# A fused eight-batch transformer kernel on one Trainium2 core: down products of the experts with exchanged operands and a sum turned on TensorE, row maxima finished sooner, a subtraction of the query and key parts started later, and one gram product in two parts

## The chip, the cores and the metric

One core of a Trainium2 chip runs the whole program. The metric is the device time of one execution in microseconds, the median of several. The engines are TensorE (PE: matrix products, and PEld: its weight loads), VectorE (DVE), ScalarE (ACT), GpSimd (POOL) and SyncE (SP, which issues DMAs); each runs its own instruction list in order and waits for the others on semaphores. TensorE writes to PSUM banks only; GpSimd works here on SBUF only.

## The reference, cut to what matters

Eight batches of 256 tokens with 128 features go through four residual layers. The change touches the fourth (the experts), and the order of steps of the others.

```python
x = x + xattn0(layernorm(x), ctx)   # 16 heads of 8, sliding window of 128 keys, softmax
x = x + ffn0(layernorm(x))          # quantised linear 128->512, depthwise conv of 3, silu, quantised linear back
x = x + xattn1(layernorm(x), ctx)   # 16 heads of 64, no softmax: scores @ v
x = x + moe(layernorm(x))
# moe: 16 experts of 64 (4 chosen by groups), plus a shared one of 128
g = einsum('nh,ehm->enm', x, w_gate); u = einsum('nh,ehm->enm', x, w_up)
inter = silu(g) * u
y_e = einsum('enm,emh->enh', inter, w_down)
y = einsum('ne,enh->nh', combine, y_e) + shared
```

## The kernel before

The program is written engine by engine; a list of calls for each engine sets its order, and a semaphore for each kind of value (`have(engine, name, batch, k)` waits for it) sets what waits for what. A Python function `iteration(t)` on each engine is one pass; passes 1 to 7 run, most of them inside a hardware loop. In pass `t` the first attention and the first half of the quantised layer work for batch `t`, the second half of the quantised layer, the second attention and the experts for batch `t - 1`, and the projections and row maxima of the first attention for batch `t + 1`. A last stage, `final_experts`, does the experts of batch 7.

Names that the text below uses:

- `gate_up(b, c)`, chunk c of 9: TensorE multiplies the tokens x4T with two weights of 128 columns, giving gate and up in PSUM bank `R[c % 3]` (two M banks and F0). ScalarE makes `ga` (silu), VectorE's `gate_by_up` (L1737, inter<-ga,M or ga,F) multiplies, counting `m_b`; GpSimd's `weigh` (L543) multiplies chunks 0 to 7 by the combine weights `cbs`, counting `m_c`.
- `down(b, c)` (L1173): for each half t of the tokens a product with the stationary operand `inter[:, c, half]` and the moving operand `md[:, c, :]`, added up in bank Y, which is F1. `finish(b)` (L1743) adds x3 and writes y; SP's `store` sends it out.
- `row_unit(b, k)` ("scores k"): 16 small products (L949) after one that lays the mask; `row_max` (L1516) takes the maxima of each; `max_rows` (L957) transposes them all on TensorE, `max_parts` (L1523, L1525) makes two bf16 parts `nhl`, and SP's `spread_max` copies these into Q, for which the key products `key_pair(b, 0)` (L969, L975) wait.
- `ffn_in` (L1014 int transposed, L1018 the scales), `ffn_up` (L1031), `ffn_take` (L1578, hs), `ffn_mid` (L658, ScalarE's middle tap), `ffn_conv` (L1585, L1589, the other two taps, hc), `ffn_tanh` (L665), `ffn_silu` (L1596), `ffn_turn` (L1040), `ffn_quant2` (L1602 am, L1605 cl, L1607, L1608, L1612 s), `ffn_scale` (L1047), `ffn_out` (L671 q2b), `ffn_round2` (L1618 th, L1624 int), `ffn_down` (L1056), `add2` (L1633, x2).
- `proj` (L625) leaves a bf16 part and the value `qk`; `split_rem` (L518, GpSimd, rem) subtracts, `split_mid` (L631, ScalarE) rounds the rest, `split_low` (L522, GpSimd) subtracts again; SP keeps each part in DRAM and spreads it to Q and K.
- `gram_values(b, k)`, k = 0 to 3 (L1077, L1082), `route` (L1119, x4T), `logits` (L1125), ScalarE's `logits` (L700, lth), VectorE's `route` (from L1683, sc).
- `front` and `front_apply` (L1483, L1486, L1491): the layer norm of batch `t + 2`.

`ffn_in` of batch t waits for all nine `m_b` of batch t - 1, as it writes to F0, which gate and up chunks 2, 5 and 8 use.

Of the kernel before, what the change touches and what calls it, by code (L numbers as in the profile page):

```python
# [21 lines left out]
P = 128  # L22
# [52 lines left out]
         "gu_ps": MC, "cb_ps": EC // 2, "cb_sb": EC // 2, "g_silu": MC, "m_b": MC, "m_c": EC, "y_ps": 1, "out_sb": 1}  # L75
# [4 lines left out]
def layers_kernel(nc, a, out):  # L80
    ctx = ExitStack()
    with ctx:
# [127 lines left out]
        inter = sb("inter", [P, MC, S])  # L210
        y = sb("y", [P, T, P])
# [124 lines left out]
        def _(sp):  # L336
# [65 lines left out]
            def iteration(t, nxt=True, nxt2=True, stage2=True):  # L402
                if nxt:
                    spread_parts(t + 1)
                if nxt2:
                    load_x(t + 2)
                    load_ctxT(t + 2)
                if nxt:
                    load_ctx(t + 1)
                if nxt:  # L410
                    spread_max(t + 1)
                if stage2:
                    store(t - 1)
# [30 lines left out]
            iteration(B - 1, nxt=False, nxt2=False)  # L444
            store(B - 1)
# [4 lines left out]
        def _(pool):  # L450
# [64 lines left out]
            def split_rem(b):  # L515

                have(pool, "qk_sb", b)
                pool.tensor_tensor(rem[:, :, :], qk[:, :, :], parts[:, 0, :, :], ALU.subtract).then_inc(sem["split_r"], 1)  # L518
# [94 lines left out]
        def _(act):  # L613
# [122 lines left out]

            def last_moe(b, n):
                experts(b, 0)
                ffn_in(n)
                ffn_mid(n, 0)  # L740
                ffn_mid(n, 1)
                experts(b, 1)
                ffn_tanh(n, 0)
                experts(b, 2)
                ffn_tanh(n, 1)
                for c in range(3, 7):
                    experts(b, c)
# [65 lines left out]
            def iteration(t, stage1=True, stage2=True, nxt=True):  # L813
                if stage1 and stage2:
                    ffn_in(t - 1)
                    ffn_mid(t - 1, 0)
                if nxt:
                    front(t + 1)
# [11 lines left out]
                if stage1:  # L830
                    exps(t, 4, 6)
                if nxt:
                    split_mid(t + 1)
                if stage1 and stage2:
                    ffn_out(t - 1)
# [65 lines left out]
        def _(pe):  # L901
# [166 lines left out]
            def gram_values(b, k):  # L1068

                if k == 0:  # L1070
                    have(pe, "g_sb", b)
                    have(pe, "x2", b - 1)
                if k >= 2:
                    have(pe, "p_sb", b, k - 2)
                bank = F[1 - k % 2]
                if k < 2:
                    last = pe.matmul(bank[:, :], G[:, :], WkT[:, 4 * P * k:4 * P * k + 4 * P], start=True, stop=True)  # L1077
                else:
                    for i in range(4):
# [4 lines left out]
                last.then_inc(sem["p_ps"], 1)  # L1084
# [92 lines left out]

            def experts(b, rows, up):
# [19 lines left out]
                down(b, 0)  # L1198
                combine(b, 2)
                scores(5)  # L1200
                down(b, 1)
                gate_up(b, 7)
                down(b, 2)
                combine(b, 3)
                down(b, 3)
                scores(6)
                gate_up(b, 8)
                down(b, 4)
                scores(7)
                down(b, 5)  # L1210
                down(b, 6)
                if up is not None:
                    ffn_in(up)
                if rows is not None:
                    max_rows(rows)
                down(b, 7)
# [3 lines left out]
                down(b, 8)  # L1220
# [116 lines left out]
            def iteration(t, stage1=True, stage2=True, nxt=True):  # L1337
# [6 lines left out]
                if stage1:  # L1344
                    key_pair(t, 0)
                if stage2:
# [124 lines left out]
        def _(dve):  # L1471
# [273 lines left out]

            made = []
# [104 lines left out]
            def iteration(t, stage1=True, stage2=True, nxt=True, nxt2=True, second=False):  # L1851
# [5 lines left out]
                if stage1 and stage2:  # L1857
                    ffn_conv(t - 1, 0)
                    ffn_conv(t - 1, 1)
                    ffn_silu(t - 1, 0)  # L1860
# [25 lines left out]
                elif stage2:  # L1886
# [9 lines left out]
                    for c in range(AHEAD, MC):  # L1896
# [3 lines left out]
                        if nxt2 and c == MC - 2:  # L1900
                            front_apply(t + 2)
# [144 lines left out]
```

## Time and profile before

| | |
|---|---|
| median of 3 runs | 399.45 us (398.69 to 401.64) |
| the profiled execution | 399.75 us, its span 398.0 us |
| TensorE busy | 347.3 us, 87% of the span |
| VectorE busy | 309.0 us, 78% |
| ScalarE busy | 194.7 us, 49% |
| GpSimd busy | 115.7 us, 29% |
| TensorE clock granted | 0.957 of full speed over the span, 1.00 from 109 us to 323 us |
| chain that ended last | PE 41%, DVE 33%, issue 11%, ACT 5% |

The span runs from the first to the last instruction. A timeline row gives the start in us, the time from the first start to the last end of the merged instructions, the engine, line and operation, the tiles written and read, and how many; in brackets how long the engine had been idle and which engine's row ended that. Rows of one engine overlap by some hundredths of a us, as an instruction starts before the one ahead of it has drained, so the distance of two starts tells what an instruction takes of its engine.

### The profile page before, as it was taken

Reading aid. Unit: us, or ns where it says so; the run is one execution under the profiler, and the core shown is the slowest. Engines: PE = TensorE matmul, PEld = TensorE weight load, DVE = VectorE, ACT = ScalarE, POOL = GpSimd, SP = SyncE. Lnnn points to the kernel's source line nnn. Section 1 sums busy time; section 2 is a strip of 40 time slices with the busy share of each in tenths; the row PEclk is TensorE's granted clock in tenths of the full one; section 3 lists DMA queues with packets and bytes.
Section 4 is the critical chain, followed back from the end, with each engine's and each line's share of the span. In section 5 each row is a group of like instructions: output and inputs, shape, how many; then the busy total and the mean of one; then the engine's idle time right before and its main releaser. Section 6 shows DMA issues by size and latency. Waiting matters only on the chain.

```text
span 398.0 us, 14334 instructions
## 1 busy us (share of the span) xinstructions
PE 347.3 (87%) x5508; PEld 268.8 (68%) x5508; DVE 309.0 (78%) x1037; ACT 194.7 (49%) x400; POOL 115.7 (29%) x184
## 2 busy tenths in 40 slices
PE   1859898899989999999989998999999998895896
PEld 1736575666777677766877686767776677664675
DVE  6826958977987799869986898779877888697563
ACT  5513522843584338643674349434854465352232
POOL 3701613221612251333323061216032410203403
PEclk9975896999999999999999999999999999997889
DMA  6663156131013200320012100410040000000000
GB/s 185 198 134 112 30 118 198 30 105 41 2 30 91 71 2 15 92 61 15 15 48 81 40 0 28 115 40 0 19 114 23 1 16 3 2 2 0 2 13 14
DMA packets 21851, 20.95 MB, mean 53 GB/s; under 512 B 4408, under 2 KB 19000, under 8 KB 21816
## 3 DMA queue, kind: packets, MB, share of 16 engines
q1 hardware_dynamic: 20920, 17.56, 15.7%
q10 hardware_dynamic: 896, 2.92, 2.8%
q8 instruction: 22, 0.36, 0.4%
q14 instruction: 13, 0.11, 0.1%
HBM read 16.09 MB, written 4.24 MB: 51 GB/s over the span
## 4 chain that ended last, share of the span: by engine, by line
PE 41%; DVE 33%; issue 11%; ACT 5%; DVEq 3%; DMA 3%; POOL 3%; ACTq 1%; SPq 0%; POOLq 0%
PE F L1173 7%; DVE hc L1585 3%; PE A L949 3%; DVE hc L1589 3%; DVE am L1602 2%; PE M L1138 2%; DVE l_xn_s L1491 2%; PE F L1138 2%; PE M L1139 2%; PE M L994 2%; PE F L1139 2%; DVE hs L1578 2%; PE F L1077 2%; PE F L1082 2%; DVE hc L1596 1%
## 5 line engine op out<-in xcount | busy, mean ns | idle before, releaser
L543 POOL TENSOR_TENSOR inter<-inter,cbs 128x256 f32<-128x256 f32 x56 | 39.4, 728 | 78.1 <-ACT cbs L718 74.7
L1173 PE MATMUL F<-md_s,inter 128*128 128x128 f32 x288 | 46.3, 293 | 1.2 <-POOL inter L551 1.1
L1516 DVE TENSOR_REDUCE mx<-A 128x4 f32<-128x384 f32 x64 | 35.0, 550 | 12.1 <-PE A L949 12.1
L1173 PEld LDWEIGHTS F<-md_s,inter 128*128 128x128 f32 x288 | 40.0, 200 | 6.2 <-POOL inter L543 2.2
L639 ACT ACTIVATE PT<-A 128x512 f32<-128x512 f32 x64 | 34.5, 591 | 7.4 <-PE A L975 6.8
L707 ACT ACTIVATE ga<-M 128x256 f32<-128x256 f32 x48 | 18.3, 382 | 38.2 <-PE M L1139 37.2
L1138 PE MATMUL M<-x4T,mg_s 128*128 128x256 f32 x96 | 32.2, 418 | 0.0
L504 POOL TENSOR_TENSOR l_ve_s<-l_mv_s,eps 128x2 f32<-128x2 f32 x32 | 6.3, 198 | 88.6 <-DVE l_mv_s L1486 88.5
L518 POOL TENSOR_TENSOR rem<-qk,parts_s 128x512 f32<-128x512 f32 x8 | 9.3, 1162 | 75.3 <-ACT qk L625 75.3
L1491 DVE TENSOR_SCALAR l_xn_s<-x_s,l_mv_s,l_rs_s 128x128 f32<-128x128 f32 x62 | 26.2, 464 | 6.2 <-POOL l_rs_s L507 6.2
L1139 PE MATMUL M<-x4T,mu_s 128*128 128x256 f32 x96 | 29.4, 389 | 0.0
L949 PEld LDWEIGHTS A<-K,Q 48*32 48x32 bf16 x1024 | 13.7, 96 | 15.8 <-issue 15.4
L949 PE MATMUL A<-K,Q 48*32 48x96 bf16 x1024 | 23.9, 215 | 0.0
L507 POOL TENSOR_TENSOR l_rs_s<-l_ve_s,mhalf 128x2 f32<-128x2 f32 x32 | 22.3, 698 | 3.3 <-POOL l_ve_s L504 1.4
L658 ACT ACTIVATE hc<-hs,columns_s 128x256 f32<-128x256 f32 x32 | 17.2, 591 | 7.2 <-DVE hs L1578 7.2
L1139 PEld LDWEIGHTS M<-x4T,mu_s 128*128 128x128 f32 x96 | 18.8, 196 | 2.7
L1737 DVE TENSOR_TENSOR inter<-ga,M 128x256 f32<-128x256 f32 x48 | 19.8, 413 | 1.0 <-ACT ga L707 0.9
L969 PE MATMUL A<-identb,mask_t 64*128 64x512 bf16 x64 | 13.7, 401 | 5.5 <-DMA Q<-nhl 3.9
L1093 PE MATMUL M<-Z_s,Wq_s 128*128 128x128 f32 x112 | 18.5, 292 | 0.0
L1138 PEld LDWEIGHTS M<-x4T,mg_s 128*128 128x128 f32 x96 | 15.9, 197 | 2.6 <-DVE inter L1737 0.4
L718 ACT ACTIVATE cbs<-M 128x512 f32<-128x512 f32 x16 | 9.6, 597 | 16.3 <-PE M L1159 16.3
L1082 PE MATMUL F<-BV,GK 128*64 128x128 f32 x256 | 17.5, 279 | 0.0
(299 smaller groups left out, 875.3 us busy)
## 6 DMA issues: line engine op xcount, KB each, us to landing
Q<-qd SPq DMA_DIRECT2D x48, 64.0 KB, 2.5
K<-kd SPq DMA_DIRECT2D x38, 80.0 KB, 2.6
qd<-parts_s SPq DMA_DIRECT2D x24, 64.0 KB, 1.5
kd<-parts_s SPq DMA_DIRECT2D x24, 64.0 KB, 1.6
x_s<-in_x SPq DMA_DIRECT2D x8, 128.0 KB, 2.2
ctxT_s<-in_ctxT SPq DMA_DIRECT2D x8, 128.0 KB, 2.1
ctxn<-in_ctx SPq DMA_DIRECT2D x8, 128.0 KB, 2.3
ctx_all<-in_ctxT SPq DMA_DIRECT2D x1, 1024.0 KB, 6.9
```

Source lines behind the costliest of these rows:

```text
L507: pool.tensor_tensor(lrs[p][:, :], lve[p][:, :], mhalf[:, :], ALU.pow).then_inc(sem[p + "_rs"], 1)
L543: pool.tensor_tensor(inter[:, c, :], inter[:, c, :], cbs[:, c % 4, :], ALU.mult)\
L639: nc.scalar.activation(PT[:, n % 2, 8 * (k % 2):8 * (k % 2) + 8, :].rearrange("p h q -> p (h q)"), A[k % 2][:, :], ACT.Exp).then_inc(sem[" ...
L949: tile = pe.matmul(bank[QT * j:QT * j + QT, KT * h:KT * h + KT], Q[r0:r0 + ROWS, HG * j4 + h, q0:q0 + QT], K[r0:r0 + ROWS, HG * j4 + h, q0 ...
L1082: last = pe.matmul(bank[D1 * odd:D1 * odd + D1, P * i:P * i + P], GK[:, D1 * h:D1 * h + D1], BV[:, h, :], start=True, stop=True, skip_grou ...
L1093: pe.matmul(bank[:, 0:P], Wq[:, c, :], Z[:, c, :], start=(c == 0), stop=False)
L1138: pe.matmul(bank[:, 0:S], mg[:, c, :], x4T[:, :], start=True, stop=True)
L1139: pe.matmul(bank[:, S:2 * S], mu[:, c, :], x4T[:, :], start=True, stop=True)\
L1173: last = pe.matmul(Y[:, P * t:P * t + P], inter[:, c, P * t:P * t + P], md[:, c, :], start=(c == 0 and t == 0), stop=(c == end), skip_grou ...
L1491: v.tensor_scalar(xn[p][:, t, :], src[:, t, :], lmv[p][:, t, 0:1], lrs[p][:, t:t + 1], ALU.subtract, ALU.mult).then_inc(sem[p + "_xn"], 1)
L1516: v.tensor_reduce(mx[:, HG * hg:HG * hg + HG, t], A[(k + 1) % 2][:, 0:HG * KT] .rearrange("p (h c) -> p h c", c=KT), AX.X, ALU.max).then_i ...
L1737: v.tensor_tensor(inter[:, c, :], ga[:, c % RING, :], R[c % RING][:, S:2 * S], ALU.mult)\
```

## The change

The nine down chunks of passes 1 to 6 become one product each: the weights `md[:, c, :]` are stationary and all 256 columns of `inter[:, c, :]` move, so bank Y holds the sum with features in the partitions. One pass later ScalarE copies it to `yT`, TensorE transposes its two halves back into Y, and VectorE's `finish_turned` adds x3, now between the convolution and silu. The store goes out a pass later. At the end of a pass `max_rows` stands before the last three down chunks, VectorE takes row maximum 7 ahead of the layer norm of batch t + 2, and makes the parts of the maxima ahead of gate product 8. GpSimd's `split_rem` waits for the scale s of the batch that the quantised layer works on, and ScalarE's `ffn_out` goes ahead of `split_mid`. Gram values 3 is split into two halves around `route`. `final_experts` and `last_experts` keep the old form of `down`.

```diff
@@ sync @@
+                if not isinstance(t, int) or t >= 2:
+                    store(t - 2)
                 if nxt2:
                     load_x(t + 2)
...
-                if stage2:
-                    store(t - 1)
@@ gpsimd @@
             def split_rem(b):
 
                 have(pool, "qk_sb", b)
+                have(pool, "q2_s", b - 2)
@@ scalar @@
+            def turned_sum(b):
+                have(act, "y_ps", b)
+                nc.scalar.activation(yT[:, :], Y[:, 0:S], ACT.Copy).then_inc(sem["yT_sb"], 1)
...
                     ffn_mid(t - 1, 0)
+                if not isinstance(t, int) or t >= 2:
+                    turned_sum(t - 2)
                 if nxt:
                     front(t + 1)
@@ tensor @@
                     have(pe, "h_sb", b, t)
+                    if t == 1 and not last_batch(b):
+                        have(pe, "out_sb", b - 1)
...
+            def down_turned(b, c):
+
+                if c < EC:
+                    have(pe, "m_c", b, c)
+                else:
+                    have(pe, "m_b", b)
+                ins = pe.matmul(Y[:, 0:S], md[:, c, :], inter[:, c, :], start=(c == 0), stop=(c == MC - 1))
+                if c == MC - 1:
+                    ins.then_inc(sem["y_ps"], 1)
+
+            def turn_sum(b):
+                have(pe, "yT_sb", b)
+                for t in range(T):
+                    last = pe.transpose(Y[:, P * t:P * t + P], yT[:, P * t:P * t + P], ident[:, :])
+                last.then_inc(sem["yt_ps"], 1)
...
                     key_pair(t, 0)
+                if not isinstance(t, int) or t >= 2:
+                    turn_sum(t - 2)
                 if stage2:
                     mix(t - 1, 4, 6)
...
                     gram_values(t, 2)
+                    gram_values(t, 3, 0, 2)
                 if stage2:
                     route(t - 1)
                 if stage1:
-                    gram_values(t, 3)
+                    gram_values(t, 3, 2, 4)
@@ vector @@
+            def finish_turned(b):
+                have(dve, "yt_ps", b)
+                v.tensor_tensor(y[:, :, :], Y[:, 0:S].rearrange("p (t d) -> p t d", t=T), x3[:, :, :], ALU.add)\
+                    .then_inc(sem["out_sb"], 1)
...
-                        if nxt2 and c == MC - 2:
-                            front_apply(t + 2)
...
                 if nxt:
+                    row_max(t + 1, MC - 2)
+                if nxt2:
+                    front_apply(t + 2)
+                if nxt:
                     max_parts(t + 1)
-                if nxt:
+                    gate_by_up(t - 1, MC - 1)
                     ffn_take(t, 0)
                     ffn_take(t, 1)
-                if stage2 and nxt:
-                    finish(t - 1)
+                if nxt:
+                    have(dve, "out_st", t - 2)
```

VectorE at the end of a pass and the start of the next, in the loop: mx is a row maximum, inter a gate product, l_xn the layer norm of batch t + 2, y the output. Before:

```order
L1516 TENSOR_REDUCE mx<-A 128x4
...
L1491 TENSOR_SCALAR l_xn_s<-x_s,l_mv_s,l_rs_s 128x128 x2
...
L1737 TENSOR_TENSOR inter<-ga,F 128x256
...
L1516 TENSOR_REDUCE mx<-A 128x4
...
L1523 TENSOR_SCALAR nhl<-A 32x128
L1525 SCALAR_TENSOR_TENSOR nhl<-A,nhl 32x128
L1578 TENSOR_TENSOR hs<-F,q1b 128x2x256
L1578 TENSOR_TENSOR hs<-M,q1b 128x2x256
...
L1743 TENSOR_TENSOR y<-F,x_s 128x256
```

and in the changed kernel, to silu:

```order
L1547 TENSOR_REDUCE mx<-A 128x4
...
L1547 TENSOR_REDUCE mx<-A 128x4
...
L1522 TENSOR_SCALAR l_xn_s<-x_s,l_mv_s,l_rs_s 128x128 x2
...
L1554 TENSOR_SCALAR nhl<-A 32x128
L1556 SCALAR_TENSOR_TENSOR nhl<-A,nhl 32x128
...
L1768 TENSOR_TENSOR inter<-ga,F 128x256
L1609 TENSOR_TENSOR hs<-F,q1b 128x2x256
L1609 TENSOR_TENSOR hs<-M,q1b 128x2x256
...
L1779 TENSOR_TENSOR y<-F,x_s 128x256
L1627 SCALAR_TENSOR_TENSOR hc<-th_s,hc 128x512 x2
```

The last gate product moved behind the maxima, and y behind the convolution.

TensorE over the same end of a pass: L1173 (before) and L1196 (after) are down chunks, A<-ident,mx the transpose of the maxima, F<-identb,int and M<-ident,iv are `ffn_in`. Before:

```order
L1173 MATMUL F<-md_s,inter 128x128 x2
...
L1173 MATMUL F<-md_s,inter 128x128 x2
...
L1014 MATMUL F<-identb,int 128x128 x2
L1018 MATMUL M<-ident,iv 128x128 x2
...
L957 MATMUL A<-ident,mx 32x128
...
L1173 MATMUL F<-md_s,inter 128x128 x2
```

and in the changed kernel:

```order
L1196 MATMUL F<-inter,md_s 128x256
...
L966 MATMUL A<-ident,mx 32x128
...
L1196 MATMUL F<-inter,md_s 128x256
...
L1023 MATMUL F<-identb,int 128x128 x2
L1027 MATMUL M<-ident,iv 128x128 x2
...
L1196 MATMUL F<-inter,md_s 128x256
```

The transpose of the maxima moved ahead of one down chunk and of `ffn_in`.

ScalarE in the middle of a pass: PT are the exps, parts_s<-rem is `split_mid`, q2b is `ffn_out`. Before:

```order
L639 ACTIVATE PT<-A 128x512 x2
L631 ACTIVATE parts_s<-rem 128x512
L671 ACTIVATE q2b<-F 128x256
L115 REGISTER_ALU
L639 ACTIVATE PT<-A 128x512 x2
```

and in the changed kernel:

```order
L642 ACTIVATE PT<-A 128x512 x2
L674 ACTIVATE q2b<-F 128x256
L634 ACTIVATE parts_s<-rem 128x512
L115 REGISTER_ALU
L642 ACTIVATE PT<-A 128x512 x2
```

`split_mid` moved behind `ffn_out`, next to exps 6 and 7.

## Rows read from the trace of the kernel before

**Rows 1.** The page, busy time, share of the span and instructions of each engine

```profile
PE 347.3 (87%) x5508; PEld 268.8 (68%) x5508; DVE 309.0 (78%) x1037; ACT 194.7 (49%) x400; POOL 115.7 (29%) x184
```

**Rows 2.** Timeline of VectorE, behind silu, pass 3 to 4

```profile
208.92 0.61 DVE L1633 SCALAR_TENSOR_TENSOR x_s<-F,iv,x1k_s 128x128 f32<-128x128 f32 x2 [0.49 <-PE F L1056]
...
246.46 0.82 DVE L1605 TENSOR_TENSOR cl<-am,least 128x2 f32<-128x2 f32 x1
...
250.24 0.75 DVE L1624 TENSOR_SCALAR int<-th_s 128x512 bf16<-128x512 f32 x2
251.49 0.61 DVE L1633 SCALAR_TENSOR_TENSOR x_s<-F,iv,x1k_s 128x128 f32<-128x128 f32 x2 [0.49 <-PE F L1056]
```

**Rows 3.** Timeline of VectorE at the handover between two passes

```profile
234.84 0.55 DVE L1516 TENSOR_REDUCE mx<-A 128x4 f32<-128x384 f32 x1
235.31 0.75 DVE L1491 TENSOR_SCALAR l_xn_s<-x_s,l_mv_s,l_rs_s 128x128 f32<-128x128 f32 x2
235.99 0.41 DVE L1737 TENSOR_TENSOR inter<-ga,F 128x256 f32<-128x256 f32 x1
...
237.48 0.28 DVE L1523 TENSOR_SCALAR nhl<-A 32x128 bf16<-32x128 f32 x1 [0.62 <-PE A L957]
...
238.15 0.69 DVE L1578 TENSOR_TENSOR hs<-F,q1b 128x512 f32<-128x512 f32 x1
...
239.35 0.42 DVE L1743 TENSOR_TENSOR y<-F,x_s 128x256 f32<-128x256 f32 x1
...
242.85 1.47 DVE L1596 SCALAR_TENSOR_TENSOR hc<-th_s,hc 128x512 f32<-128x512 f32 x2
```

**Rows 4.** Timeline of TensorE at the same handover

```profile
235.12 0.35 PE L949 MATMUL A<-K,Q 48*32 48x96 bf16 x16
...
236.45 0.29 PE L1014 MATMUL F<-identb,int 128*128 128x128 bf16 x2
...
237.63 0.38 PE L1031 MATMUL F<-q1T,w1q 128*128 128x256 bf16 x2
...
240.44 0.39 PE L969 MATMUL A<-identb,mask_t 64*128 64x512 bf16 x2 [0.65 <-DMA Q<-nhl]
```

**Rows 5.** Timeline of ScalarE, from the handover to exps 6 and 7

```profile
239.88 0.36 ACT L617 ACTIVATE xnT<-M 128x256 f32<-128x256 f32 x1
...
242.96 0.63 ACT L665 ACTIVATE th_s<-hc 128x512 f32<-128x512 f32 x1 [0.17 <-DVE hc L1589]
...
249.04 1.09 ACT L639 ACTIVATE PT<-A 128x512 f32<-128x512 f32 x2 [0.18 <-PE A L975]
```

**Rows 6.** Single lines of VectorE: duration ns min/median/max, first and last start

```profile
L1605 DVE TENSOR_TENSOR cl<-am,least x8: 160/821/957, 76.0 to 359.5; 128x2 f32<-128x2 f32 x8
...
L1618 DVE TENSOR_TENSOR th_s<-hc,q2b x16: 678/684/819, 78.5 to 363.0; 128x512 f32<-128x512 f32 x16
...
L1570 DVE TENSOR_SCALAR int<-big x8: 293/507/720, 62.1 to 347.5; 128x256 bf16<-128x256 f32 x8
```

**Rows 7.** Chain that ended last, product rows: start, us of its own, what

```profile
230.57 0.64 PE F L1173 x4
...
231.65 0.43 PE M L1139 x2
232.08 0.45 PE F L1173 x4
```

**Rows 8.** Timeline of GpSimd, the two subtractions

```profile
246.10 1.16 POOL L518 TENSOR_TENSOR rem<-qk,parts_s 128x512 f32<-128x512 f32 x1 [10.38 <-ACT qk L625]
248.01 1.16 POOL L522 TENSOR_TENSOR parts_s<-rem,parts_s 128x512 bf16<-128x512 f32 x1 [0.74 <-ACT parts_s L631]
```

**Rows 9.** Timeline of TensorE at gram values 3

```profile
216.93 0.44 PE L1119 MATMUL M<-ident,l_xn_s 128*128 128x128 f32 x2 [0.68 <-DVE l_xn_s L1491]
217.29 1.09 PE L1082 MATMUL F<-BV,GK 128*64 128x128 f32 x16
```

**Rows 10.** Timeline of VectorE, the start of its `route`

```profile
219.28 0.19 DVE L1683 SCALAR_TENSOR_TENSOR sc<-lth,gbh 128x32 f32<-128x32 f32 x1 [1.68 <-ACT lth L700]
```

More of the change, by code:

```diff
@@ L74 @@
          "lg_ps": 1, "lg_th": 1, "gate": 21, "cT_ps": 1, "cT_sb": 1,
-         "gu_ps": MC, "cb_ps": EC // 2, "cb_sb": EC // 2, "g_silu": MC, "m_b": MC, "m_c": EC, "y_ps": 1, "out_sb": 1}
+         "gu_ps": MC, "cb_ps": EC // 2, "cb_sb": EC // 2, "g_silu": MC, "m_b": MC, "m_c": EC, "y_ps": 1, "yT_sb": 1, "yt_ps": 1, "out_sb": 1}
 for _p in ("l1", "l2", "l3", "l4"):
@@ L210, in layers_kernel @@
         inter = sb("inter", [P, MC, S])
+        yT = sb("yT", [P, S])
         y = sb("y", [P, T, P])
@@ L400, in _, with iteration @@
             keep_pad()
-            def iteration(t, nxt=True, nxt2=True, stage2=True):
+            def iteration(t, nxt=True, nxt2=True):
                 if nxt:
                     spread_parts(t + 1)
+                if not isinstance(t, int) or t >= 2:
+                    store(t - 2)
                 if nxt2:
@@ L444, in _ @@
             iteration(B - 1, nxt=False, nxt2=False)
+            store(B - 2)
             store(B - 1)
@@ L831, in iteration @@
                     exps(t, 4, 6)
+                if stage1 and stage2:
+                    ffn_out(t - 1)
                 if nxt:
                     split_mid(t + 1)
-                if stage1 and stage2:
-                    ffn_out(t - 1)
                 if stage1:
@@ L1066, in gram, with gram_values @@
                 last.then_inc(sem["g_ps"], 1)
-            def gram_values(b, k):
+            def gram_values(b, k, first=0, last_pair=4):
                 if k == 0:
@@ L1072, in gram_values @@
                     have(pe, "x2", b - 1)
-                if k >= 2:
+                if k >= 2 and first == 0:
                     have(pe, "p_sb", b, k - 2)
@@ L1078, in gram_values @@
                 else:
-                    for i in range(4):
+                    for i in range(first, last_pair):
                         for odd in range(2):
@@ L1083, in gram_values @@
                                              BV[:, h, :], start=True, stop=True, skip_group_check=True)
-                last.then_inc(sem["p_ps"], 1)
+                if last_pair == 4:
+                    last.then_inc(sem["p_ps"], 1)
             def mix(b, first, last):
@@ L1197, in experts @@
                 gate_up(b, 6)
-                down(b, 0)
+                down_turned(b, 0)
                 combine(b, 2)
                 scores(5)
-                down(b, 1)
+                down_turned(b, 1)
                 gate_up(b, 7)
-                down(b, 2)
+                down_turned(b, 2)
                 combine(b, 3)
-                down(b, 3)
+                down_turned(b, 3)
                 scores(6)
                 gate_up(b, 8)
-                down(b, 4)
+                down_turned(b, 4)
                 scores(7)
-                down(b, 5)
-                down(b, 6)
+                down_turned(b, 5)
+                if rows is not None:
+                    max_rows(rows)
+                down_turned(b, 6)
                 if up is not None:
                     ffn_in(up)
-                if rows is not None:
-                    max_rows(rows)
-                down(b, 7)
+                down_turned(b, 7)
                 if up is not None:
@@ L1219, in experts @@
                     ffn_up(up, 1)
-                down(b, 8)
+                down_turned(b, 8)
             def last_experts(b, n):
@@ L1859, in iteration @@
                     ffn_conv(t - 1, 1)
+                if not isinstance(t, int) or t >= 2:
+                    finish_turned(t - 2)
+                if stage1 and stage2:
                     ffn_silu(t - 1, 0)
@@ L1895, in iteration @@
                         norm_apply("l2", x1, t)
-                    for c in range(AHEAD, MC):
+                    for c in range(AHEAD, MC - 1):
                         gate_by_up(t - 1, c)
```

## The prediction

> **What bounds the kernel now.** I read the page first: TensorE is busy for 87% of the span and VectorE for 78%, every other engine for under half [rows 1]. Neither is full, so the order of waits decides. The work is a loop over eight batches; the same row comes back every 42.57 us (the add that makes x2, at 208.92 and 251.49 [rows 2]), so one pass of the loop, from 208.92 to 251.49, is worth reading closely, and a stall there is paid six times (passes 1 to 6; pass 7 lacks the next batch).
>
> Then the timeline of each engine at the handover between passes. VectorE runs without a gap up to the last row maximum, waits 0.62 us for TensorE's transpose of the maxima (L957), makes the two parts of the maxima (nhl), rescales h (hs), adds the output (`finish`, y, a row of 0.42 us of which 0.33 are its own and the rest lies under the next) and goes on to the convolution (hc) and silu [rows 3]. TensorE is just as tight there: it starts `ffn_in` (L1014) at 236.45, right behind the product of two down chunks, and 0.05 us after the last gate product on VectorE ends (235.99 + 0.41) [rows 3, 4]. So two chains meet within 0.1 us: gate product 8 to `ffn_in` to `ffn_up` (237.63 + 0.38 = 238.01) to hs, and maxima to nhl to hs at 238.15. The gap that TensorE shows (0.65 us at 240.44, for the DMA of the maxima [rows 4]) ends a chain that nobody later waits for: exps and tanh follow on ScalarE, but tanh of the second half starts at 242.96 on VectorE's convolution, not on ScalarE's queue [rows 5].
>
> Behind the handover VectorE's chain goes on: silu, TensorE's transposes, the maxima am, the small steps cl to s, then th and int, then x2. The cl step takes 0.82 us in the median and 0.16 at the least, for 128x2 numbers [rows 6].
>
> **The change, part by part.** All positions below are on this pass's clock.
>
> *Down products with exchanged operands.* Nine chunks, each now one product of 256 columns in place of two of 128. The pair takes 0.45 us, one 256-column product of the same type 0.43 [rows 7]. That is 0.02 us, 0.18 per pass and about 1 us in all, if it all lay on the path; only five of the nine stand ahead of the point that decides (scores 7), so I count 0.07 us per pass there and inside the terms below. The loads of weights fall by half, but the rows show them hidden, since a pair with twice the loads takes only 0.02 us more. The Trainium skill's page "TensorE: Matmul & The Clock Gate", section "Back-to-back issue gap", says on the other hand that in a real stream both the load and the product set the spacing (81 ns at 128 columns in place of 53 ns); by that rule the pair would give back a third of its time. The trace doesn't agree with that here (0.45 against 0.43 us); it is a rival below.
>
> *The turned sum.* ScalarE copies Y to yT (like xnT, 0.36 us [rows 5], of which I count 0.26 as its own and the rest as overlap) between the first two `ffn_mid` and xnT, TensorE transposes it twice in a place where it has time, VectorE's `finish` moves from ahead of the convolution to behind it. On VectorE this takes 0.33 us off the way to the convolution and puts it where silu waited for tanh.
>
> *Sooner maxima (term A, the handover).* VectorE's order is now row maximum 6, row maximum 7, l1 apply, nhl, nhl, gate product 8, hs. Row maximum 7 needs scores 7, whose last row ends at 235.12 + 0.35 = 235.47 [rows 4], 0.07 sooner by the products: start 235.44. Then 0.47 us for it (0.55 in the row, less the overlap with the next, as 234.84 to 235.31), 0.53 for the two l1 rows (0.68 here from the first's start to the gate product's, 0.15 of it under a GpSimd row that is over by then), twice about 0.33 for nhl [rows 3]: gate product 8 starts at about 237.10 and ends at 237.51, where it ended at 236.40. `ffn_in` on TensorE waits for all nine gate products, since its bank F0 is the last one's. So it starts at 237.55 in place of 236.45, and TensorE stands idle for about 0.9 us. From there 1.49 us to hs, by the same rows as before less the transpose of the maxima, which no longer stands between (238.01 + 0.04 - 236.45 - 0.11): 239.04 in place of 238.15, which is 0.9 later. Without `finish` the convolution could start 0.33 sooner, but now it waits for ScalarE's `ffn_mid` (hs end 239.73, first mid end 240.37): its four pairs end at 243.75, finish takes until 244.0, silu runs to 245.30. Before, silu ended at 242.85 + 1.47 = 244.32 [rows 3]. **A = +1.0 us** for each of six handovers. Bounds: -0.3 (the handover costs nothing and only the moved finish counts) and +1.3 (yT's full 0.36 us and a wait of tanh behind exps come on top). What is late next is the key product's exps, which start about 1.1 us later than now and are still in time for the values.
>
> *Later subtraction (term B).* GpSimd's rem (246.10, 1.16 us [rows 8]) now waits for s. VectorE's cl at 246.46 ends at 247.28, when rem ends (247.26): it is held for as long as rem runs, and where it isn't it takes 0.16 [rows 2, 6]. **B = -0.65 us**, six times. The Trainium skill's page "SBUF — State Buffer", section "Who interferes with whom", gives the rule: a VectorE instruction with two SBUF inputs, or in a two-port mode, and a GpSimd one that reads SBUF exclude each other for a whole instruction. The trace agrees (0.82 for 0.16). Read against this change, it says that term C below is to be paid.
>
> *What the later subtraction pushes (term C).* s now ends at 247.68 + 1.0 - 0.65 = 248.03, so rem runs 248.05 to 249.21. ScalarE's copy of it (split_mid, 0.63 us, now behind q2b) stands in front of exps 6 and 7: they start at 249.78 for 249.04 [rows 5], +0.74. And GpSimd's second subtraction (split_low, 1.16 us) is ready at 249.92, where th (249.23 to about 250.5) and int run on VectorE. Before, it ran 248.01 to 249.17 [rows 8] and met only the start of th, which took 0.82 us for 0.68 [rows 6]. Now it falls between th and int. int is a TENSOR_SCALAR like L1570, which takes 0.29 us alone and 0.72 under a GpSimd row [rows 6]. Both th (1.2 us), the subtraction (1.16) and both int (0.33 + 0.42) come one behind another: last int ends at 249.23 + 1.2 + 1.16 + 0.75 = 252.34, against 250.24 + 0.75 = 250.99 [rows 2]. x2 moves by 1.35 us, of which A and B explain 0.35. **C = +1.0 us**, six times. If the subtraction comes late enough to pass behind int, C is what ScalarE's order leaves, 0.74 - 0.35 = +0.4. That is the lower bound; 1.3 (it holds both th as well as int) the upper. I take 1.0, since cl, th and L1570 all were held by a GpSimd row that they met.
>
> *Gram values in two parts (term D).* TensorE stands 0.68 us ahead of `route` (216.93), then does gram values 3 whole (217.29, 1.09 us) ahead of the logits [rows 9]. With half of it in the gap, 0.52 us of it no longer stand between, and the logits can start at 217.9, when x4T is there. Z and lth on ScalarE follow at once. VectorE's sc waits 1.68 us for lth now [rows 10] and starts 0.49 us sooner: 0.52 less the 0.03 by which x4T comes after the half product. **D = -0.49 us**, seven times. Bounds: 0 and -0.6.
>
> *Smaller edits.* The store leaves one pass later, behind the spreads on SP's queue; the x and ctx loads stand behind it, but their first use (l1 statistics of batch t+2) is 8 us later. The spreads of the low part start 2 us later, and I put their landing 3 us ahead of scores 0. Both at nothing; gone is that cover if the parts come later by over 3 us.
>
> **The sum.** 6 x 1.0 - 6 x 0.65 + 6 x 1.0 - 7 x 0.49 = 6.0 - 3.9 + 6.0 - 3.4 = +4.7 us. Against the profiled execution's own 399.75 us (its span is 398.0, 1.75 lie around it) that is 404.4; the median of the three runs, 399.45, lies 0.3 under it, so **404.1 us**. A difference of over 1% is about what a measurement of this kernel can tell from none.
>
> **Rivals.**
> 1. *The handover is absorbed (faster).* For it: VectorE had 0.62 us of idle time and TensorE 0.65 for the DMA of the maxima, both of which end here. It decides if gate product 8 ends before TensorE is through with down 6 (about 236.5), so that `ffn_in` isn't held. Then A is -0.3 and C is at 0.4: 6 x (-0.3 - 0.65 + 0.4) - 3.4 = -6.7, 392.7; with C at 1.0 it is 396.3, middle 394.5. Against it: the four rows put ahead of the gate product are worth 1.1 us, and no row between is idle. Chance 0.17.
> 2. *The second subtraction does not stop VectorE.* GpSimd's row gets in behind int, or th and int are past. C = 0.4: 4.7 - 3.6 = +1.1, 400.5. For it: before, th lost only 0.14 us to an overlap of 0.27. Against: the rows of cl and of L1570. Chance 0.25.
> 3. *TensorE is spaced by its weight loads*, and half the loads give time back. For it: a pair behind the small row products takes 0.64 us for 0.45 [rows 7], so 0.19 of a load can be exposed. If each chunk gave back that much, 0.19 would come at down 7, which stands on the chain to hs, and 0.1 or so each at scores 7 (VectorE is the later one beyond that) and in the middle of the downs: 6 x 0.35 = 2.1 off, 402.0. Against it: behind another 256-column product the pair shows no such time, and behind small ones a single product has the same first load to wait for. This is the rule of the TensorE page of the Trainium skill named above. Chance 0.05.
> 4. *The later spreads or the lock cost more*, as TensorE waits at scores 0 for the low part's DMA, or the bounds of A and C hold at their ends: 6 x 0.6 more, 407.7. Chance 0.08.
> The forecast itself, 404.1 with 402 to 406.5 of its own, has 0.45.
>
> **How the numbers follow.** From 394.5 (the middle of rival 1, half of whose chance lies below) to 407.5 the range leaves out about 0.13; the terms' own bounds fall inside. Over 1% faster is below 395.5: most of rival 1 and no other, 0.16. Over 1% slower is above 403.4: most of the forecast's case and rival 4, 0.45. Within 1%: 0.39, rivals 2 and 3, a part of the forecast's own width and the upper end of rival 1.
>
> **What the changed profile would show.** A: TensorE idle ahead of `ffn_in` for 0.9 us with the gate product as releaser, hs over 0.5 us later after the maxima than before, and no wait for the DMA at key pair 0. B: cl at 0.16 us in all rows. C: int or th over 0.7 us, and a wait of ScalarE for rem ahead of exps 6. D: the wait ahead of sc at 1.2 us. I am wrong if `ffn_in` isn't held, if int stays at 0.42, or if a pass is below 42.6 us: the forecast has 43.4.

## The result, and the profile after

| | |
|---|---|
| before, median of 4 runs | 400.54 us (398.69 to 402.45) |
| changed, median of 4 runs | 405.20 us (404.89 to 406.63) |
| ratio | 1.0123, 95% interval 1.0063 to 1.0183 |
| forecast | 404.1 us, range 394.5 to 407.5 |

The kernel is slower by 1.2%, and the interval leaves out 1. The ratios here and below aren't the quotients of the medians beside them; the two differ by up to 0.3%. The profiled execution took 406.63 us with a span of 404.9; it is the slowest of the four. The page of the changed kernel, busy time, share and instructions of each engine:

```profile
PE 353.1 (87%) x5412; PEld 264.1 (65%) x5412; DVE 311.5 (77%) x1037; ACT 194.8 (48%) x406; POOL 118.4 (29%) x184
```

The shares hardly move, so they don't show where the time went; the waits do. VectorE at the same handover as [rows 3]:

```profile
238.04 1.18 DVE L1547 TENSOR_REDUCE mx<-A 128x4 f32<-128x384 f32 x2
239.13 0.59 DVE L1522 TENSOR_SCALAR l_xn_s<-x_s,l_mv_s,l_rs_s 128x128 f32<-128x128 f32 x2
239.69 0.28 DVE L1554 TENSOR_SCALAR nhl<-A 32x128 bf16<-32x128 f32 x1
...
240.21 0.40 DVE L1768 TENSOR_TENSOR inter<-ga,F 128x256 f32<-128x256 f32 x1
242.24 0.69 DVE L1609 TENSOR_TENSOR hs<-F,q1b 128x512 f32<-128x512 f32 x1 [1.63 <-PE F L1040]
...
246.87 0.42 DVE L1779 TENSOR_TENSOR y<-F,x_s 128x256 f32<-128x256 f32 x1
247.20 1.29 DVE L1627 SCALAR_TENSOR_TENSOR hc<-th_s,hc 128x512 f32<-128x512 f32 x2
```

And TensorE there, for [rows 4]:

```profile
238.53 0.70 PE L1196 MATMUL F<-inter,md_s 128*128 128x256 f32 x2
239.27 0.28 PE L966 MATMUL A<-ident,mx 128*32 128x128 f32 x1
239.39 0.66 PE L1196 MATMUL F<-inter,md_s 128*128 128x256 f32 x2
240.66 0.28 PE L1023 MATMUL F<-identb,int 128*128 128x128 bf16 x2 [0.62 <-DVE inter L1768]
...
241.72 0.38 PE L1040 MATMUL F<-q1T,w1q 128*128 128x256 bf16 x2
...
243.80 0.39 PE L978 MATMUL A<-identb,mask_t 64*128 64x512 bf16 x2
```

The trade shows here. The maxima are done before hs and key pair 0 (L978) no longer waits for a DMA, but `ffn_in` (L1023) starts 0.05 us after the gate product (240.21 + 0.40), and VectorE idles 1.63 us for what follows from it. VectorE behind silu and at the start of its route, for [rows 2] and [rows 10]:

```profile
250.63 0.16 DVE L1636 TENSOR_TENSOR cl<-am,least 128x2 f32<-128x2 f32 x1
...
252.57 1.28 DVE L1649 TENSOR_TENSOR th_s<-hc,q2b 128x512 f32<-128x512 f32 x2
253.77 1.72 DVE L1655 TENSOR_SCALAR int<-th_s 128x512 bf16<-128x512 f32 x2
255.98 0.61 DVE L1664 SCALAR_TENSOR_TENSOR x_s<-F,iv,x1k_s 128x128 f32<-128x128 f32 x2 [0.49 <-PE F L1067]
...
265.94 0.49 DVE L1714 SCALAR_TENSOR_TENSOR sc<-lth,gbh 128x32 f32<-128x32 f32 x1 [1.28 <-ACT lth L703]
...
299.74 0.61 DVE L1664 SCALAR_TENSOR_TENSOR x_s<-F,iv,x1k_s 128x128 f32<-128x128 f32 x2 [0.49 <-PE F L1067]
```

cl is down from 0.82 to 0.16 us, the two int are up from 0.75 to 1.72, sc from 0.19 to 0.49. GpSimd in the same stretch, for [rows 8]:

```profile
251.34 1.16 POOL L521 TENSOR_TENSOR rem<-qk,parts_s 128x512 f32<-128x512 f32 x1 [12.42 <-DVE s L1643]
253.24 1.63 POOL L525 TENSOR_TENSOR parts_s<-rem,parts_s 128x512 bf16<-128x512 f32 x1 [0.74 <-ACT parts_s L634]
```

The second subtraction starts under th, takes 1.63 us for 1.16 itself, and ends at 254.87; int had been there since 253.77.

A pass can be cut at six rows of VectorE (the first of x2, sc, row maximum 6, the first of hs and of am, s). The table has the mean of each stretch over the five passes from the first x2 to the sixth, taken from the starts of these rows, for the two kernels:

| stretch, us | before | changed | difference | forecast |
|---|---|---|---|---|
| x2 to sc | 10.37 | 9.91 | -0.46 | -0.49 (D) |
| sc to row maximum 6 | 15.57 | 15.90 | +0.33 | 0 |
| row maximum 6 to hs | 3.31 | 4.17 | +0.86 | +0.9 (A) |
| hs to am | 7.00 | 7.07 | +0.07 | +0.1 (A) |
| am to s | 2.38 | 1.72 | -0.66 | -0.65 (B) |
| s to x2 | 3.96 | 4.95 | +0.99 | +1.0 (C) |
| the pass | 42.59 | 43.71 | +1.12 | +0.86 |

From the first of these rows x2 to the seventh the profiled executions take 254.6 us before and 261.1 in the changed kernel, 6.5 us more; the spans differ by 6.9 and the medians by 4.7. The part ahead of the first x2 varies between the profiled runs of all kernels, from 79.8 to 83.7 us, so the passes are the better ruler, and the experiments are read by the same table.

### The profile page after: what moved, and what is told of

Same layout as the page of the kernel before. It is cut to its first block, busy times and chain, and to the rows that moved or that the text cites. A ratio compares the mean times of both kernels' runs of the same rounds, so it can differ in the third digit from the quotient of the medians.

```text
span 404.9 us, 14163 instructions
## 1 busy us (share of the span) xinstructions
PE 353.1 (87%) x5412; PEld 264.1 (65%) x5412; DVE 311.5 (77%) x1037; ACT 194.8 (48%) x406; POOL 118.4 (29%) x184
## 3 DMA queue, kind: packets, MB, share of 16 engines
HBM read 16.09 MB, written 4.24 MB: 50 GB/s over the span
## 4 chain that ended last, share of the span: by engine, by line
DVE 38%; PE 37%; issue 11%; ACT 4%; DVEq 3%; POOL 3%; DMA 3%; ACTq 1%; SPq 0%; POOLq 0%
PE F L1196 4%; DVE hc L1616 3%; DVE rden_s L1563 3%; DVE l_xn_s L1522 3%; PE O L1003 3%; DVE hc L1620 3%; PE A L958 2%; DVE hc L1627 2%; DVE mx L1547 2%; DVE int L1655 2%; PE M L1150 2%; PE F L1051 2%; DVE inter L1768 2%; PE F L1150 2%; PE M L1151 2%
## 5 line engine op out<-in xcount | busy, mean ns | idle before, releaser
L1196 PE MATMUL F<-inter,md_s 128*128 128x256 f32 x108 | 34.4, 400 | 0.0
L1196 PEld LDWEIGHTS F<-inter,md_s 128*128 128x128 f32 x108 | 17.1, 189 | 3.6 <-POOL inter L546 1.9
L978 PE MATMUL A<-identb,mask_t 64*128 64x512 bf16 x64 | 16.1, 414 | 2.2 <-ACT PT L642 1.6
```

What stands on the lines that cost most here:

```text
L1196: ins = pe.matmul(Y[:, 0:S], md[:, c, :], inter[:, c, :], start=(c == 0), stop=(c == MC - 1))
```

## The experiments

Each experiment is told with the stretch of the table that it was made for. Times are medians, each beside that of the kernel before measured along with it, and "the changed kernel" stands for the one with all edits.

**h1.** Gate product 8 directly behind row maximum 6.

```diff
                 if nxt:
+                    gate_by_up(t - 1, MC - 1)
                     row_max(t + 1, MC - 2)
...
                     max_parts(t + 1)
-                    gate_by_up(t - 1, MC - 1)
```

> The changed kernel with one move: VectorE makes gate product 8 directly behind row maximum 6, ahead of row maximum 7, the l1 rows and the parts of the maxima. The changed kernel's pass (x2 to x2) is 43.77 us in its trace. My theory (ffn_in on TensorE is held by gate product 8, term A): ffn_in starts about 1.0 us sooner after row maximum 6, hs 1.0 us sooner, the pass is 42.8 us and the time about 399.3 us. Rival (the handover is later for another reason, such as the ScalarE copy yT or the turned sum, and ffn_in would not be the one that is late): the pass stays within 0.3 us of 43.77 and the time above 403.5 us.

Measured: row maximum 6 to hs 3.56 us for 4.17, the pass 43.11 for 43.71; 403.52 us against 400.18, ratio 1.0114 (1.0062 to 1.0166). So the gate product is 0.6 of the 0.86 us: less than the 1.0 of the theory, more than the 0.3 that the rival allowed. The median is 4.2 us over the 399.3 expected; two of its four runs had a granted clock of 0.949. At 0.966 one took 401.42 us, 3.5 to 3.9 less than the changed kernel at 0.965, which fits 6 x 0.6. TensorE of h1 shows who has the rest:

```profile
236.76 0.70 PE L1196 MATMUL F<-inter,md_s 128*128 128x256 f32 x2
237.66 0.28 PE L966 MATMUL A<-ident,mx 128*32 128x128 f32 x1 [0.20 <-DVE mx L1547]
237.78 0.66 PE L1196 MATMUL F<-inter,md_s 128*128 128x256 f32 x2
238.27 0.28 PE L1023 MATMUL F<-identb,int 128*128 128x128 bf16 x2
```

The gate product ended at 237.14, but TensorE stood at the transpose for row maximum 7, with down 6 and `ffn_in` queued behind it.

**h2.** As h1, and the transpose of the maxima behind `ffn_in` again.

```diff
-                if rows is not None:
-                    max_rows(rows)
                 down_turned(b, 6)
                 if up is not None:
                     ffn_in(up)
+                if rows is not None:
+                    max_rows(rows)
```

> The changed kernel with gate product 8 directly behind row maximum 6 (as h1) and also the transpose of the maxima on TensorE back behind ffn_in. In h1 the way from row maximum 6 to hs is 3.56 us for 4.17 in the changed kernel and 3.31 in the kernel before. Theory (the rest of 0.3 us is TensorE's wait for row maximum 7 in front of down 6 and ffn_in): 3.2 us, the pass 42.8 us, the time about 399.5 us. Rival (the rest belongs to something else, as ScalarE's q1T or the register instructions): 3.5 us and a pass of 43.1 us or more.

Measured: row maximum 6 to hs 3.10 us, the pass 42.65; 400.25 us against 400.72, ratio 1.0002 (0.9955 to 1.0049). VectorE and TensorE of h2:

```profile
237.26 0.41 DVE L1768 TENSOR_TENSOR inter<-ga,F 128x256 f32<-128x256 f32 x1
237.59 0.55 DVE L1547 TENSOR_REDUCE mx<-A 128x4 f32<-128x384 f32 x1
...
239.28 0.28 DVE L1554 TENSOR_SCALAR nhl<-A 32x128 bf16<-32x128 f32 x1 [0.63 <-PE A L966]
...
239.93 0.69 DVE L1609 TENSOR_TENSOR hs<-F,q1b 128x512 f32<-128x512 f32 x1
```

```profile
242.24 0.39 PE L978 MATMUL A<-identb,mask_t 64*128 64x512 bf16 x2 [0.69 <-DMA Q<-nhl]
```

The waits of before are back, 0.63 us on VectorE and 0.69 for the DMA, and the pass is 1.06 us shorter than the changed kernel's. The waits that the sooner maxima removed were worth nothing. Row maximum 6 to hs is even 0.2 us shorter than in the kernel before (3.31).

**s2.** The kernel before with the later subtraction alone, as the change has it.

```diff
                 have(pool, "qk_sb", b)
+                have(pool, "q2_s", b - 2)
...
-                if nxt:
-                    split_mid(t + 1)
                 if stage1 and stage2:
                     ffn_out(t - 1)
+                if nxt:
+                    split_mid(t + 1)
```

> The kernel before with only the later subtraction as the change has it (rem behind s, split_mid behind ffn_out). Theory (terms B and C are a pair that belongs to this edit alone): am to s 1.72 us for 2.38, s to x2 4.95 for 3.96, the pass 42.9 us, the time 402 us. Rival (C comes of the later handover in the changed kernel, not of this edit): s to x2 stays at 4.0 and the pass falls to 41.9 us, 396.5 us.

Measured: am to s 1.72, s to x2 4.95, the pass 42.84; 400.59 us against 399.45, ratio 1.0033 (1.0001 to 1.0065). B and C both come of this edit alone, and as it stands it costs a quarter of a us for a pass (42.9 us was expected for it; the median stayed 1.4 us under the 402 expected). The same picture stands in its trace, th free and int held:

```profile
246.94 0.16 DVE L1606 TENSOR_TENSOR cl<-am,least 128x2 f32<-128x2 f32 x1
...
248.87 1.28 DVE L1619 TENSOR_TENSOR th_s<-hc,q2b 128x512 f32<-128x512 f32 x2
250.07 1.72 DVE L1625 TENSOR_SCALAR int<-th_s 128x512 bf16<-128x512 f32 x2
```

**l1.** The changed kernel, the second subtraction behind int and `split_mid` behind exps 6 and 7.

```diff
             def split_low(b):
                 have(pool, "split_mid", b)
+                have(pool, "q2_int", b - 2)
...
-                if nxt:
-                    split_mid(t + 1)
                 if stage1:
                     exps(t, 6, 2 * NB)
+                if nxt:
+                    split_mid(t + 1)
```

> The changed kernel with GpSimd's second subtraction (split_low) waiting for both int rows of VectorE, and ScalarE's split_mid moved behind exps 6 and 7. My theory (term C: the second subtraction holds int, and split_mid holds exps 6 and 7): from s to x2 it takes 3.85 us again for 4.94, the pass is 42.7 us, the time about 398.8 us. Rival (the parts of the queries and keys, now 2 us later still, hold scores 0 through their DMAs, or s to x2 stays long for another reason): the wait moves to TensorE ahead of row unit 0 or the pass stays over 43.2 us, 402 us or more.

Measured: s to x2 3.98 for 4.95 (3.85 was expected), the pass 42.79; 400.51 us against 400.18, ratio 1.0027 (0.9992 to 1.0061). VectorE, then GpSimd:

```profile
248.47 1.28 DVE L1650 TENSOR_TENSOR th_s<-hc,q2b 128x512 f32<-128x512 f32 x2
249.67 0.76 DVE L1656 TENSOR_SCALAR int<-th_s 128x512 bf16<-128x512 f32 x2
```

```profile
250.51 1.16 POOL L526 TENSOR_TENSOR parts_s<-rem,parts_s 128x512 bf16<-128x512 f32 x1 [2.11 <-DVE int L1656]
```

int is back at 0.76 and x2 comes as soon after s as before, with cl still free. In the passes of the table TensorE waits for no DMA of the later parts; its one wait for K, at 57 us, is 1.10 us here for 0.49 before. The median is 1.7 us over the 398.8 expected, though the pass is within 0.1 of its 42.7.

This run undid two things at once, the lock and `split_mid` in front of the exps, and they weren't tried apart. TensorE tells what it can, `ffn_down` (F<-w2q,int) and the value products ahead of it (M<-PT,V), before:

```profile
250.18 0.65 PE L994 MATMUL M<-PT,V 128*32 128x64 f32 x32
250.80 0.64 PE L1056 MATMUL F<-w2q,int 128*128 128x128 bf16 x8
```

and in the changed kernel:

```profile
254.19 0.65 PE L1003 MATMUL M<-PT,V 128*32 128x64 f32 x32 [0.64 <-ACT PT L642]
255.29 0.64 PE L1067 MATMUL F<-w2q,int 128*128 128x128 bf16 x8 [0.46 <-DVE int L1655]
```

The wait for int ended last, so the lock set the time of x2. But TensorE had also waited 0.64 us for the later exps. The value products take at most 0.62 us (250.18 to 250.80), so without the lock `ffn_down` would have started at about 254.8: 3.8 us after s for 3.3 before. By this estimate up to 0.5 of the 0.99 us would have stayed with ScalarE's order alone; it was hidden under the lock.

**g1.** The changed kernel, gram values 3 whole.

```diff
                     gram_values(t, 2)
-                    gram_values(t, 3, 0, 2)
...
-                    gram_values(t, 3, 2, 4)
+                    gram_values(t, 3)
```

> The changed kernel with gram values 3 whole again behind route. Theory now (the sooner logits gain 0.39 us from x2 to sc, but VectorE's sc then falls under GpSimd's residual row and takes 0.49 us for 0.19, so only 0.09 us is left): the pass grows by 0.1 us to 43.86, the time is 405.8 us, and sc takes 0.19 us. Rival (term D as predicted, 0.49 us gained for good): the pass grows by 0.4 to 0.5 us, the time is 408.4 us.

Measured: x2 to sc 10.31 for 9.91, sc to row maximum 6 15.57 for 15.90, sc itself 0.19 us, the pass 43.79 for 43.71; 407.19 us against 400.18, ratio 1.0206 (1.0153 to 1.0259). The passes say what was expected, 0.08 us. Its median is 2 us above the changed kernel's, and part of that goes with the granted clock: at 0.965 two of its runs took 405.36 and 406.04 us, three of the changed kernel's 404.89 to 405.34.

**g2.** The changed kernel, the residual row of GpSimd behind sc.

```diff
             def residual(b):
                 have(pool, "x_in", b)
+                if not isinstance(b, int) or b >= 2:
+                    have(pool, "gate", b - 2, 0)
```

> The changed kernel with GpSimd's residual row (xres) waiting for VectorE's first row of route (sc). Theory (the lock at sc eats 0.3 us of the gain of the split gram values): sc takes 0.19 us again, the pass is 43.47 us, the time 403.4 us. Rival (the 0.3 us from sc to the next row are not GpSimd's doing): sc stays at 0.49 us and the pass at 43.77 us; or the residual row then holds another row of VectorE, and the gain is nil.

Measured: sc 0.19 us, but sc to row maximum 6 16.09 us for 15.90 and the pass 43.89; 406.28 us against 400.18, ratio 1.0179 (1.0132 to 1.0226). The theory's 43.47 us for a pass and 403.4 us missed; the second half of the rival came true. GpSimd and VectorE in the changed kernel:

```profile
221.89 0.73 POOL L514 TENSOR_TENSOR xres_s<-x_s,bo_s 128x256 f32<-128x256 f32 x1
```

```profile
222.17 0.50 DVE L1714 SCALAR_TENSOR_TENSOR sc<-lth,gbh 128x32 f32<-128x32 f32 x1 [1.28 <-ACT lth L703]
```

and in g2:

```profile
222.84 0.72 POOL L516 TENSOR_TENSOR xres_s<-x_s,bo_s 128x256 f32<-128x256 f32 x1 [0.51 <-DVE sc L1716]
```

```profile
222.57 0.19 DVE L1716 SCALAR_TENSOR_TENSOR sc<-lth,gbh 128x32 f32<-128x32 f32 x1 [1.28 <-ACT lth L705]
...
222.88 0.71 DVE L1720 TENSOR_TENSOR pair_max<-sc 128x16 f32<-128x16 f32 x1
```

The stall moved with the GpSimd row: now a row of 16 numbers takes 0.71 us, to the end of xres, for 0.17 in the changed kernel.

**r1.** The changed kernel, the residual row between the norms l4 and l2.

```diff
             def residual(b):
                 have(pool, "x_in", b)
+                if not isinstance(b, int) or b >= 2:
+                    have(pool, "l4_xn", b - 2)
...
+                if nxt:
+                    residual(t + 1)
                 if stage1:
                     norm("l2", t)
-                if nxt:
-                    residual(t + 1)
```

> The changed kernel with GpSimd's residual row between the norms of l4 and l2, waiting for VectorE's l4 rows. Theory (the lock at sc takes 0.33 us of term D, and a residual row that falls where VectorE has no two-input row costs nothing): sc 0.19 us, sc to row maximum 6 15.57 us for 15.90, the pass 43.38 us, the time about 2 us under the changed kernel. Rival (wherever the residual row goes it holds a row of VectorE or the norm of l2 and the rms scale after it): the pass stays at 43.7 us.

Measured: sc 0.19, sc to row maximum 6 15.57, the pass 43.38; 405.24 us against 400.72, ratio 1.0132 (1.0078 to 1.0187). The row now stands at 221.76, where VectorE has only layer norm statistics with one input:

```profile
221.76 0.73 POOL L516 TENSOR_TENSOR xres_s<-x_s,bo_s 128x256 f32<-128x256 f32 x1 [0.77 <-DVE l_xn_s L1524]
```

```profile
221.54 0.48 DVE L1516 BATCH_NORM_STATS2 l_st_s<-x_s 128x6 f32<-128x128 f32 x2
222.11 0.25 DVE L1519 BATCH_NORM_AGGREGATE l_mv_s<-l_st_s 128x2 f32<-128x6 f32 x2
223.64 0.19 DVE L1716 SCALAR_TENSOR_TENSOR sc<-lth,gbh 128x32 f32<-128x32 f32 x1 [1.28 <-ACT lth L705]
```

The 0.33 us for a pass came as expected. The 2 us in the median did not show: three of its four runs had a granted clock of 0.945 to 0.953, three of the changed kernel's four 0.965.

**t1.** The kernel before with the turned down products, the turned sum and the moved add alone.

```diff
-                down(b, 0)
+                down_turned(b, 0)
...
+                if not isinstance(t, int) or t >= 2:
+                    finish_turned(t - 2)
+                if stage1 and stage2:
                     ffn_silu(t - 1, 0)
...
-                if stage2 and nxt:
-                    finish(t - 1)
```

> The kernel before with the exchanged down products, the turned sum and the output add moved behind the convolution, and nothing else of the change (old order at the handover, old start of the subtraction, gram values 3 whole). The pass of the kernel before is 42.59 us. My theory (the add that leaves the way to the convolution, 0.33 us, comes back in full, because the convolution then waits for ScalarE's ffn_mid and silu for the moved add): hs to am takes 7.07 us for 7.00, row maximum 6 to hs 3.3, the pass 42.6 us, the time within 1 us of the kernel before. Rival (the add's 0.33 us and the products' 0.02 us each are gained): the pass is 42.2 us, the time 2.4 us under the kernel before.

Measured: hs to am 7.07 for 7.00, row maximum 6 to hs 3.30, am to s 2.23 for 2.38 (rem comes sooner after am's start and holds cl for less), the pass 42.53; 399.79 us against 400.72, ratio 0.9993 (0.9944 to 1.0043). VectorE of t1:

```profile
240.10 0.68 DVE L1607 TENSOR_TENSOR hs<-M,q1b 128x512 f32<-128x512 f32 x1
240.85 0.98 DVE L1614 SCALAR_TENSOR_TENSOR hc<-hs,columns_s,hc 128x256 f32<-128x256 f32 x2
...
244.12 0.42 DVE L1777 TENSOR_TENSOR y<-F,x_s 128x256 f32<-128x256 f32 x1
```

The convolution starts 0.75 us after hs's second row where nothing stands between, for 0.61 between hs's own rows (239.49 to 240.10): it waits for ScalarE's `ffn_mid`. The add then stands ahead of silu for 0.34 us, and silu's two rows take 1.29 us for the 1.47 of before [rows 3], as they no longer wait for tanh between them. What is left of all this is the 0.07 us from hs to am. The largest edit of the change is worth nothing either way.

**c3.** The changed kernel with the mends of h2, l1 and r1 together.

```diff
+                    gate_by_up(t - 1, MC - 1)
                     row_max(t + 1, MC - 2)
...
                 if up is not None:
                     ffn_in(up)
+                if rows is not None:
+                    max_rows(rows)
...
+                have(pool, "q2_int", b - 2)
...
+                    have(pool, "l4_xn", b - 2)
```

> The changed kernel with all mends: gate product 8 first and the transpose of the maxima behind ffn_in, the second subtraction behind int and split_mid behind exps 6 and 7, the residual row between the norms. Theory (the terms are separate and add up): 43.71 - 0.97 - 0.97 - 0.33 = 41.4 us for a pass, 1.15 us less than the kernel before, about 393.5 us. Rival (with the chain through VectorE shortened, TensorE or the late parts of the queries and keys set the pass): 42 us or more and a time over 396.5 us.

Measured: the pass 41.45 us; 393.69 us against 400.72, ratio 0.9834 (0.9795 to 0.9873). The terms add up within 0.1 us (43.71 - 0.93 - 1.06 - 0.33 = 41.39 by the passes of l1, h2 and r1). One pass of c3, from x2 to x2:

```profile
204.74 0.61 DVE L1667 SCALAR_TENSOR_TENSOR x_s<-F,iv,x1k_s 128x128 f32<-128x128 f32 x2 [0.49 <-PE F L1070]
214.71 0.19 DVE L1717 SCALAR_TENSOR_TENSOR sc<-lth,gbh 128x32 f32<-128x32 f32 x1 [1.28 <-ACT lth L706]
...
246.18 0.61 DVE L1667 SCALAR_TENSOR_TENSOR x_s<-F,iv,x1k_s 128x128 f32<-128x128 f32 x2 [0.49 <-PE F L1070]
```

**c4.** The kernel before, with the edits of s2 and l1, the gram values in two parts and r1's residual row; old down products, old handover.

```diff
+                have(pool, "q2_s", b - 2)
...
+                have(pool, "q2_int", b - 2)
...
+                    gram_values(t, 3, 0, 2)
                 if stage2:
                     route(t - 1)
                 if stage1:
-                    gram_values(t, 3)
+                    gram_values(t, 3, 2, 4)
...
+                    have(pool, "l4_xn", b - 2)
```

> The kernel before with old down products and old handover, and only the later subtraction in its mended form (rem behind s, the second subtraction behind int, split_mid behind exps 6 and 7), the gram values in two parts and the residual row between the norms. Theory (the turned products and the sooner maxima add nothing, the lock at cl and the wait ahead of sc are the whole gain): 42.59 - 0.66 - 0.40 = 41.5 us for a pass, about 394 us, within 0.3% of c3. Rival (the turned products or the moved add carry a part of c3's gain): 41.8 us or more, 396 us.

Measured: the pass 41.51 us; 392.51 us against 399.45, ratio 0.9848 (0.9796 to 0.9900). Within 0.1 us for a pass and 0.3% in time this is c3, without the turned products and without what c3 keeps of the new order at the handover (row maximum 7 ahead of the layer norm). What c3 gains over c4 from row maximum 6 to hs, 3.10 us for 3.31, it mostly loses again from hs to am (7.07 for 7.00) and from x2 to sc (10.00 for 9.94).

## Why the prediction was right, and where it wasn't

- **What bounds the kernel.** Right: VectorE's chain through the handover, am, x2 and sc set the pass, and each term showed in the stretch where it was put.
- **A, the handover, +1.0.** Measured +0.93 (0.86 to hs, 0.07 behind it). The way was partly wrong: it was put down to gate product 8 alone, but undoing that gave 0.6 us (h1). Gate product 8 is the wait that ended last in the changed kernel; under it lay another, TensorE's queue, where the transpose of the maxima waited for row maximum 7 in front of down 6 and `ffn_in`. With both undone it was 1.07 (h2). The prediction counts four rows newly put ahead of the gate product; they are three (row maximum 7 and two nhl), and its 1.1 us is right for three. The moved add was taken to give nothing net, and gave nothing (t1).
- **B, -0.65.** Measured -0.66 (s2 shows it alone).
- **C, +1.0.** Measured +0.99, and in its rows as foretold: int is held until the second subtraction ends. l1 undid it with both of its mends together. ScalarE's order, priced at 0.4 as the lower bound, didn't add to the lock; the estimate from TensorE's rows (l1) leaves up to 0.5 to it had the lock been gone.
- **D, -0.49 for a pass.** The step that failed. The logits do come sooner, x2 to sc is 0.46 us less. But the edit moved sc under GpSimd's residual row, which holds it for 0.33 us, so 0.13 was left, and undoing the edit costs only 0.08 (g1). The prediction had read this lock for the subtractions and not asked what else its own gains would move onto a GpSimd row.
- **Turned products, about nothing.** Right (t1). TensorE's 0.45 us for a pair is 0.43 for one product here (two records 0.216 us apart), and the pass of t1 is 42.53 us for 42.59, so the half of the weight loads that is saved was hidden before. The rule of the Trainium skill's page "TensorE: Matmul & The Clock Gate", section "Back-to-back issue gap", that the load and the product together set the spacing, does not show for these products; its figure for a product of 128 columns alone is about 56 ns, where the prediction has 53.
- **The sum.** +4.7 was forecast, +4.7 measured in the medians. That they agree so closely is luck. By the passes it was 6 x 1.12 = 6.7, of which 2.0 is what the lock took back from D. Runs of like granted clock say the same: at 0.965 to 0.966 the kernel before took 398.45 to 399.24 us in five runs, and the changed kernel 404.89 to 405.34 in three, 5.7 to 6.9 us more. The four runs of the kernel before happened to lie high, with their median of 400.54, and that hid the 2.0 us of D.
- **The rivals.** That the handover is absorbed, that the second subtraction doesn't stop VectorE, and that weight loads set TensorE's pace all fell. The late parts of queries and keys caused no wait in the passes of the table, not even in l1 where they are later still.

## What to carry to other kernels

Two engines that exclude each other need their rows placed against one another, not only behind what they wait for: the wait that freed cl paid only once the next GpSimd row had a wait too (s2 lost 0.25 us for a pass, c4 gained 1.08 with the other mends), and each gain upstream must be checked for the row that it now falls under. A wait that an engine shows (here 0.63 and 0.69 us) is not a reason to move work ahead of another engine's releaser; first ask whether anything late follows from it. Of five edits made together, measure each alone: here two small ones, mended, carry all of a 1.5% gain (c4), and the largest is worth nothing (t1). And a run that undoes two things shows what they cost together, not which of them it was.

## What the runs showed that I had not expected

A GpSimd row can be held as well as hold. The sum of term C had it so, with th, the subtraction and int one behind another, and the rows show it: the second subtraction took 1.63 us for 1.16 where it came while th was running, and int then waited for its end (253.24 + 1.63 = 254.87 against int's start at 253.77). A stalled VectorE row of 16 numbers per partition took 0.71 us. The Trainium skill's page "SBUF — State Buffer", section "Who interferes with whom", says that whoever issues first gets the pair for the whole instruction and the other fully blocks; both directions are in this trace.

The kernel before took from 396.69 to 402.62 us in the 17 runs beside s2 and c4, and its runs go by TensorE's granted clock over the span: 0.969 in the runs of 396.69 and 397.26, 0.949 to 0.953 in those over 400.4. The passes in the middle of the span are granted the full 2.4 GHz in the profiled execution (1.00 from 70 to 363 us); what lies below that is the start (0.83 over the first 70 us) and the end (0.85 from 363 us on). That the time goes with the clock is seen; that the clock alone makes the difference wasn't tried. It is why a change of 2 us is read from the passes and not from four runs.
